# An audio-tower kernel: the second expert layer in quarters of the array, the third bias as fp16 products, and a new order of the work

## The chip, the cores and the metric

The kernel runs on one core of one Trainium2 chip. The metric is the device time of one execution in microseconds; the figure for the kernel before is the median of three runs.

## What is computed

The input x is (32, 750, 64). The reference, cut to what matters:

```python
y = depthwise_conv(x, taps=5, stride=2) + b             # (32, 375, 64)
yn = (y - mean) * rsqrt(var + 1e-3) * gamma + beta      # over time and channels of a batch
h = where(yn > 0, yn, alpha * yn)
h = h + attention(layernorm(h))                         # linear: k2 and q2 are normed squares
f = layernorm(h)
gates = softmax over the two largest of six router logits
h1 = relu(f @ w1[e] + b1[e]); h2 = relu(h1 @ w2[e] + b2[e])
out = h + sum over the two chosen e of gate[e] * (h2 @ w3[e] + b3[e])
```

All six experts are computed for every token; a gate of 0 takes out those that were not chosen.

## The kernel before

The 32 batches are worked in 16 pairs. A pair's two batches stand side by side on the 128 partitions as 2 x 64 channels with 375 times in the free dimension (written as NT = 3 tiles of TP = 125 times), or, where tokens are on partitions, as 125 partitions with 6 groups (3 tiles x 2 batches) of 64 channels.

It is a software pipeline written out by hand. Each engine has a function `step(s, slot, at_work)` whose body is the order of that engine's instructions. In step s it works on several pairs at once, one for each stage: `on0` is pair s, `on1` is pair s - 1, and so on to `on5`, pair s - 5; `begun` marks work of step 0 alone. Helper `steps` (L334) writes out steps 0 to 5 and 16 to 20 and loops over the rest, so there are 21 steps. Every hand-over is a semaphore (`Done`, or `Chain` for the setup), and an engine's queue is strictly in the order of the body, so an instruction that waits holds all that stands behind it. What step an engine is in is its own affair: VectorE can still be at the end of step s while TensorE has begun step s + 1.

The stages of a pair in the kernel before:

- on0: SyncE loads x two steps ahead (L360); TensorE transposes it in two halves (L475, L500) into bank bx; ScalarE copies them out and makes the first tap (L736, L748, L759); VectorE makes four further taps, each dependent on the one ahead (L978, L983, L988, L996), the statistics (L1001, L1016) and with two small TensorE products (L592, L613) and a power on GpSimd (L440) the scale and shift; ScalarE applies them (L827), VectorE makes the leaky relu (L1120), TensorE centres it (L690).
- on1: the first layer norm (L919 to L949 on VectorE, the power L417 on GpSimd), split into two fp16 parts (L753, L425), transposes (L541), keys and values (L566 to L582) in banks bk, queries (L605) in bx, their squares and fourth powers (ScalarE, L784 to L821), the norms (L670 for keys, L684 for queries: six fp32 passes each, against `tokens` or `batches` of WIDE = 100 columns, of which one or two are used), and the product of keys and values (L697).
- on2: attention (L482, L944), its sum with h on GpSimd (L422), the second layer norm (L966 to L993, L429), transposes (L598) and their copy on VectorE (L1026), the router (L622, L644), the choice of the two largest logits on VectorE by some twenty operations on 125 x 36 or 125 x 6 numbers, and the first products of the first expert layer.
- on3: the end of the gates (L903 to L922), their transpose (L487) and copy (L741), their store to DRAM (L401); the first expert layer and the first products of the second.
- on4: SyncE reads the gates back, each spread over 64 partitions (L380, L386; four transfers of 281 KB); the rest of the second expert layer and its gating, the third layer, the output's transposes (L630), the sum with the residual on VectorE (L1063).
- on5: SyncE stores the output (L397).

**The expert layers.** Experts are held in J = 3 couples: expert 2j on partitions 0 to 63, expert 2j + 1 on 64 to 127. Batch b has its own bank bh[b]. The first layer is two fp16 products (high and low part of the weights) per couple and batch (L491, L529, L558, L586, L635, L655), each with a relu on ScalarE into `e1`. The second layer is six fp32 products on the whole array, one per couple and batch: `w2` is block diagonal, 128 x 128, with zeros in the two other quarters (L507, L512, L522, L650, L677, L707). VectorE reads each from its bank, applies relu and bias as a maximum with -b2 and multiplies with the gates `gb` into `e2g` (L930, L937, L954, L960, L969, L1095). The six alternate between the two banks: while VectorE gates one batch, TensorE makes the product of the other.

The third layer sums over couples and writes batch 0 to partitions 0 to 63 and batch 1 to 64 to 127 of bank bt, so that its products use one half of the array's columns each (L549). Its bias and what the maximum left out are added by three fp32 products of `b3_mix` with the transposed gates (L552; two passes each, six in all):

```python
nc.tensor.matmul(bt[b * C:(b + 1) * C, 0:T], w3[:, j, :], e2g[:, slot, j, b * NT:(b + 1) * NT, :], ...)   # L549
nc.tensor.matmul(bt[:, j * TP:(j + 1) * TP], b3_mix[:, j, :, :]..., gateT[:, slot, :], ...)               # L552
```

**The setup** runs in step 0, spread over the engines: VectorE fills constants before it and, in `begun` blocks, makes `b2_of`, `b3_of`, `own_gate` (L1029 to L1041), folded weights and low parts (L1133 to L1148), `b_wide` and `b3_mix` (L1173, L1177). Ten transfers on SyncE bring weights (`weight_loads`, L367); in the kernel before the first taps of pair 0 stand ahead of VectorE's wait for all of them. FP32 products appear in the trace as two records each, fp16 products as one.

Of the kernel before, what the change touches and what calls it, by code (L numbers as in the profile page):

```python
# [6 lines left out]
F16 = mybir.dt.float16  # L7
ALU = mybir.AluOpType
# [5 lines left out]
EPS_DIV = 1e-7  # L14
# [24 lines left out]
def audio_tower(nc, x, w, const, out, E, H, RH, TAPS):  # L39
# [19 lines left out]
    BR1 = TAPS + 6 + 2 * J  # L59
    LG0, BN0 = 134, 180  # L60
    WIDE, KN0, AT0 = 100, 200, 304

    with ExitStack() as ctx:
# [6 lines left out]
        def sem(name):  # L70
# [25 lines left out]
        w3 = sb("w3", [128, J, C])  # L96
# [5 lines left out]
        own_row = sb("own_row", [128, G])  # L102
        b3_mix = sb("b3_mix", [128, NT, 2, C])
        b2_neg = sb("b2_neg", [128, J])
# [6 lines left out]
        b2 = cols[:, TAPS + 6 + J:TAPS + 6 + 2 * J]  # L111
# [45 lines left out]
        gateT = sb("gateT", [128, 2, TP])  # L157
        gb = sb("gb", [128, 2, J, 2, NT, TP])
# [20 lines left out]
        B3 = Chain(sem("third_bias"), "parts chosen mixed spread")  # L179
# [44 lines left out]
        KEYS_VALUES0 = Done(sem("keys_values0"))  # L224
        KEYS_VALUES1 = Done(sem("keys_values1"))
# [34 lines left out]
        EXP = Done(sem("exp"))  # L260
        RECIP_SUM = Done(sem("recip_sum"))
# [9 lines left out]
        ONE2 = Done(sem("one2"))  # L271
        GAP = Done(sem("gap"))
        EXP_GAP = Done(sem("exp_gap"))
        EXP_GAP_1 = Done(sem("exp_gap_1"))
        WEIGHT1 = Done(sem("weight1"))
# [3 lines left out]
        GATES_COPIED = Done(sem("gates_copied"))  # L279
        EXPERT1_PRODUCT_00 = Done(sem("expert1_product_00"))  # L280
# [6 lines left out]
        EXPERT1_RELU_11 = Done(sem("expert1_relu_11"))  # L287
# [4 lines left out]
        EXPERT2_PRODUCT_00 = Done(sem("expert2_product_00"))  # L292
        GATED_00 = Done(sem("gated_00"))
        EXPERT2_PRODUCT_01 = Done(sem("expert2_product_01"))
        GATED_01 = Done(sem("gated_01"))
        EXPERT2_PRODUCT_10 = Done(sem("expert2_product_10"))
        GATED_10 = Done(sem("gated_10"))
        EXPERT2_PRODUCT_11 = Done(sem("expert2_product_11"))
        GATED_11 = Done(sem("gated_11"))
        EXPERT2_PRODUCT_20 = Done(sem("expert2_product_20"))  # L300
        GATED_20 = Done(sem("gated_20"))
        EXPERT2_PRODUCT_21 = Done(sem("expert2_product_21"))
        GATED_21 = Done(sem("gated_21"))
# [11 lines left out]
            (w3[:, :, :], w["w3"]),  # L315
        ]
        FILLS = 22
# [35 lines left out]
        def _(sp):  # L353
# [16 lines left out]
            def step(s, slot, at_work):  # L370
                begun, on0, on1, on2, on3, on4, on5 = at_work
                p0, p1, p2, p3, p4, p5 = s, s - 1, s - 2, s - 3, s - 4, s - 5
                if begun:
                    sp.wait_ge(SET.sem, SET.at("low_bias", 0))
                    sp.dma_start(kv_bias[1:2, :, :], kv_lo[:, :, :]).then_inc(s_b, 16)
                if on4:
                    sp.wait_ge(gates_out[slot], moved(p4, slot, 1))
# [865 lines left out]
```

## Time and profile before

| | |
|---|---|
| median of 3 runs | 356.09 us (355.97 to 356.13) |
| the profiled execution's own time | 355.44 us |
| its span, first to last instruction | 353.7 us |
| mean granted TensorE clock | 0.984 |
| busy: TensorE products, weight loads | 306.7, 212.2 us |
| busy: VectorE, ScalarE, GpSimd | 273.1, 223.0, 176.7 us |
| moved by DMA | 29.02 MB |

The span holds one core's instructions; the execution's own time is 1.74 us longer. Ends of TensorE's products are modelled, so its distances from start to start say more than its durations. Operations of VectorE and ScalarE in a row overlap by some 0.08 to 0.1 us in the records when they do not depend on each other.

### The profile page before, as it was taken

The page shows a single profiled execution, that of the slowest core. Times are in us where ns is not written, and L with a number is a line of the kernel's source. Part 1 is how long each engine was busy: PE and PEld are TensorE (multiplying, and loading weights), DVE is VectorE, ACT ScalarE, POOL GpSimd, SP SyncE. Part 2 cuts the span into 40 slices and gives each one's busy share as a digit, 9 for nine tenths or more (in the row PEclk, how much of TensorE's full clock was granted, in tenths as well). Part 3 has the DMA queues.
Part 4 walks back from the last instruction along what each step waited for, and adds up shares of the span by engine and source line. Part 5 has one row for each costly group of instructions (what it writes and reads, how often), then busy time and mean ns, then how long its engine had stood idle before and what let it go on. Part 6 is the DMA issues. An engine that isn't in the chain of part 4 may idle for free.

```text
span 353.7 us, 6675 instructions
## 1 busy us (share of the span) xinstructions
PE 306.7 (87%) x2128; PEld 212.2 (60%) x2128; DVE 273.1 (77%) x952; ACT 223.0 (63%) x504; POOL 176.7 (50%) x181
## 2 busy tenths in 40 slices
PE   0355758699999999999999999999999999988774
PEld 0243647475857575757576767676767675655332
DVE  6475458689898989898989898989898988574541
ACT  2324365877777777777777777777777876644210
POOL 0013555656565747474747474747474757432000
PEclk9999978989999999999999999999999999999999
DMA  4303000344434353535352525262626141416330
GB/s 108 78 0 81 6 2 0 86 93 94 106 95 107 91 111 80 120 75 121 71 128 69 128 61 133 56 134 57 140 55 142 51 102 47 100 41 132 88 71 22
DMA packets 43897, 29.02 MB, mean 82 GB/s; under 512 B 26888, under 2 KB 43880, under 8 KB 43880
## 3 DMA queue, kind: packets, MB, share of 16 engines
q1 hardware_dynamic: 43736, 28.80, 35.6%
q8 instruction: 8, 0.13, 0.2%
q14 instruction: 9, 0.07, 0.1%
q10 hardware_dynamic: 144, 0.01, 0.0%
HBM read 25.44 MB, written 3.36 MB: 81 GB/s over the span
## 4 chain that ended last, share of the span: by engine, by line
PE 72%; DVE 14%; ACT 5%; SPq 3%; DMA 3%; issue 2%; POOL 0%; DVEq 0%; ACTq 0%; POOLq 0%
PE bt L549 9%; PE bt L482 4%; PE bt L552 4%; PE bs L684 3%; PE bs L670 3%; PE bx L690 3%; PE bh L522 3%; PE bs L697 3%; PE bh L677 3%; PE bh L507 3%; PE bh L650 2%; PE bh L707 2%; DVE e2g L954 2%; DMA gb<-spread_gates 2%; PE bs L644 2%
## 5 line engine op out<-in xcount | busy, mean ns | idle before, releaser
L549 PE MATMUL bt<-e2g,w 128*64 128x375 f32 x192 | 33.8, 486 | 2.2 <-DVE e2g L969 1.6
L429 POOL TENSOR_TENSOR ln<-ln,minus_half 125x6 f32<-125x6 f32 x16 | 25.3, 1584 | 12.1 <-DVE ln L975 12.1
L436 POOL TENSOR_TENSOR hv<-hc,v 125x384 f32<-125x384 f32 x16 | 15.0, 935 | 30.1 <-ACT v L798 30.1
L449 POOL TENSOR_TENSOR at<-at,minus_half 125x6 f32<-125x6 f32 x16 | 21.3, 1333 | 10.6 <-DVE at L1157 10.6
L446 POOL TENSOR_TENSOR kn<-kn,minus_half 128x1 f32<-128x1 f32 x16 | 9.7, 604 | 30.1 <-DVE kn L1114 30.1
L432 POOL TENSOR_TENSOR hl<-t,hl 125x384 f16<-125x384 f32 x16 | 14.6, 914 | 19.6 <-ACT hl L778 19.6
L417 POOL TENSOR_TENSOR ln<-ln,minus_half 125x6 f32<-125x6 f32 x16 | 21.3, 1331 | 4.5 <-DVE ln L927 4.4
L778 ACT ACTIVATE hl<-t 125x384 f16<-125x384 f32 x16 | 8.4, 523 | 22.5 <-DVE t L993 22.5
L549 PEld LDWEIGHTS bt<-e2g,w 128*64 128x64 f32 x192 | 12.3, 136 | 16.8 <-issue 11.0
L422 POOL TENSOR_TENSOR h<-hvb,att 125x384 f32<-125x384 f32 x16 | 18.3, 1143 | 5.9 <-DVE att L944 5.9
L440 POOL TENSOR_TENSOR bn<-bn,minus_half 128x1 f32<-128x1 f32 x16 | 8.9, 558 | 21.8 <-DVE bn L1049 21.8
L827 ACT ACTIVATE yn<-y,bn 128x375 f32<-128x375 f32 x16 | 14.3, 891 | 8.7 <-DVE bn L1087 8.7
L736 ACT ACTIVATE xT<-bx 128x375 f32<-128x375 f32 x16 | 13.7, 853 | 8.9 <-PE bx L475 8.9
L443 POOL TENSOR_TENSOR hvb<-hv,b_wide 125x384 f32<-125x384 f32 x16 | 19.2, 1199 | 0.1
L475 PE MATMUL bx<-const_in,x_in 125*128 125x125 f32 x48 | 8.7, 294 | 10.4 <-DMA x_in<-x_dram 7.7
L781 ACT ACTIVATE e_out<-bt 128x375 f32<-128x375 f32 x16 | 7.7, 484 | 15.7 <-PE bt L552 14.1
L552 PEld LDWEIGHTS bt<-gateT,b_mix 128*128 128x128 f32 x96 | 11.9, 191 | 9.3 <-issue 9.3
L425 POOL TENSOR_TENSOR hl<-t,hl 125x384 f16<-125x384 f32 x16 | 14.7, 917 | 5.5 <-ACT hl L753 5.5
L1063 DVE TENSOR_TENSOR y_out<-bt,y_out 125x384 f32<-125x384 f32 x16 | 8.8, 551 | 9.8 <-PE bt L630 9.8
L690 PE MATMUL bx<-centre_f,h 128*125 128x130 f32 x96 | 15.1, 298 | 1.2 <-DVE h L1120 1.2
L684 PEld LDWEIGHTS bs<-batches,q 128*125 128x125 f32 x96 | 12.3, 196 | 6.4 <-issue 6.4
L670 PE MATMUL bs<-tokens,k 125*128 125x100 f32 x96 | 14.4, 288 | 1.7 <-ACT k L814 1.7
(246 smaller groups left out, 1102.4 us busy)
## 6 DMA issues: line engine op xcount, KB each, us to landing
gb<-spread_gates SPq DMA_DIRECT2D x64, 281.2 KB, 5.0
x_in<-x_dram SPq DMA_DIRECT2D x64, 93.8 KB
out_dram<-y_out SPq DMA_DIRECT2D x32, 93.8 KB
spread_gates<-gateT SPq DMA_DIRECT2D x16, 17.6 KB
const_in<-squares_const SPq DMA_DIRECT2D x1, 192.0 KB, 2.5
stack<-stack_dram SPq DMA_DIRECT2D x1, 192.0 KB
w<-w_dram SPq DMA_DIRECT2D x1, 192.0 KB
stack<-stack_dram SPq DMA_DIRECT2D x1, 96.0 KB
```

Of the source, the lines that this page charges most:

```text
L417: nc.gpsimd.tensor_tensor(ln1[:, 1 - slot, 2, :], ln1[:, 1 - slot, 1, :], minus_half[0:TP, :], ALU.pow).then_inc(RSTD1.sem, 1)
L422: nc.gpsimd.tensor_tensor(h2[:, slot, :, :], hvb[:, slot, :, :], att[:, slot, :, 0:C], ALU.add).then_inc(H2.sem, 1)
L425: nc.gpsimd.tensor_tensor(hl1[:, 1 - slot, :, 1, :], t1[:, 1 - slot, :, :], hl1[:, 1 - slot, :, 0, :], ALU.subtract).then_inc(LOW1.sem, 1)
L429: nc.gpsimd.tensor_tensor(ln2[:, 2, :], ln2[:, 1, :], minus_half[0:TP, :], ALU.pow).then_inc(RSTD2.sem, 1)
L436: nc.gpsimd.tensor_tensor(hv[:, 1 - slot, :, :].rearrange("p (j b) c -> p j b c", j=NT), centred(hc[:, 1 - slot, :]), v[:, 1 - slot, :, :, ...
L443: nc.gpsimd.tensor_tensor(hvb[:, 1 - slot, :, :], hv[:, 1 - slot, :, :], b_wide[:, :, :], ALU.add)
L449: nc.gpsimd.tensor_tensor(at[:, 1, :], at[:, 0, :], minus_half[0:TP, :], ALU.pow).then_inc(Q_RLEN.sem, 1)
L549: nc.tensor.matmul(bt[b * C:(b + 1) * C, 0:T], w3[:, j, :], e2g[:, slot, j, b * NT:(b + 1) * NT, :], start=j == 0, stop=False, skip_group_ ...
L552: i = nc.tensor.matmul(bt[:, j * TP:(j + 1) * TP], b3_mix[:, j, :, :].rearrange("p b c -> p (b c)"), gateT[:, slot, :], start=False, stop= ...
L670: i = nc.tensor.matmul(bs[:, KN0:KN0 + WIDE], k4[:, 1 - slot, 2 * j:2 * j + 2, :].rearrange("p b c -> p (b c)"), tokens[:, :], start=j == ...
L684: i = nc.tensor.matmul(bs[0:TP, AT0 + 2 * j:AT0 + 2 * j + WIDE], q4[:, 1 - slot, j, :], batches[:, :], start=True, stop=True, skip_group_c ...
L690: i = nc.tensor.matmul(bx[0:TP, j * 130:(j + 1) * 130], h[:, slot, j, :], centre_f[:, :], start=True, stop=True)
```

## The change

- **Second expert layer.** The six products become three groups, `EXPERT2_PRODUCT_0`, `_1`, `_2`, one per couple for both batches. A group has four products on 64 rows and 64 columns, one for each quarter of the array. Batch 0 has its experts where they were; batch 1 has them crossed (expert 2j on partitions 64 to 127), so its `gb` halves, its bias `b2` and its `w3` come in the crossed order. VectorE's six gating operations stay, two behind each group.
- **Third bias.** The gates are split into fp16 high and low parts and stacked as high, low, high over 126 rows (`gate_parts`); they are transposed once more (`parts_turned`), and three fp16 products with `b3_parts` (high, high, low) replace the three fp32 ones. Added per pair: a ScalarE copy of 2 x 42 columns, a VectorE subtraction of 42, a fp16 transpose, a ScalarE copy of 128 x 125.
- **Widths.** `tokens` and `batches` have 64 columns, not 100.
- **Setup.** `w3` is loaded in both orders, `b2` in both: 15 weight transfers, not 10. `b2_of` and `b3_of` are filled three times over; VectorE waits for all weights and does this ahead of the first tap; two more operations make `b3_high` and `b3_parts`.
- **Order.** Every engine's body is reordered, and stages move: keys and values to the key product are on2 (were on1), the second layer norm's end, the router and the gates' choice are on3 (were on2), the gates' transposes, store and spread and the expert layers are on4 (couple 1 of batch 1 stays with its first product a step ahead, on3), and `EXPERT2_PRODUCT_2`, the third layer, the output's transposes and the residual sum are on5. On SyncE the order in a step is: loads of x, store of the gates, spread for batch 1, spread for batch 0, store of the output. On GpSimd it is: hl2, hv, hvb, copy to y_out, power of ln1, powers of kn and at, hl1, h2, power of bn, power of ln2.

The core of the diff:

```diff
-    WIDE, KN0, AT0 = 100, 200, 304
+    WIDE, KN0, AT0 = 64, 200, 304
...
-            (w3[:, :, :], w["w3"]),
+            (w3[:, 0, :, :], w["w3"]), (w3[0:C, 1, :, :], w["w3"][C:2 * C]),
+            (w3[C:2 * C, 1, :, :], w["w3"][0:C]), (b2[:, 0, :], w["cols"][:, B2:B2 + J]),
+            (b2[0:C, 1, :], w["cols"][C:2 * C, B2:B2 + J]),
+            (b2[C:2 * C, 1, :], w["cols"][0:C, B2:B2 + J]),
...
+                if on5:
+                    if worked(p5):
+                        pe.wait_ge(GATED_11.sem, GATED_11.at(p5))
+                    pe.sem_inc(carrier)
+                    for b, odd in ((0, 0), (0, 1), (1, 1), (1, 0)):
+                        rows, at_ = slice(C * odd, C * odd + C), slice(C * (odd ^ b), C * (odd ^ b) + C)
+                        i = nc.tensor.matmul(bh[b][at_, 0:T], w2[rows, 2, C * odd:C * odd + C],
+                                             e1[rows, 1 - slot, 2, b * NT:(b + 1) * NT, :], start=True, stop=True)
+                    i.then_inc(EXPERT2_PRODUCT_2.sem, 1)
...
-                        i = nc.tensor.matmul(bt[:, j * TP:(j + 1) * TP], b3_mix[:, j, :, :].rearrange("p b c -> p (b c)"),
-                                             gateT[:, slot, :], start=False, stop=True, skip_group_check=True)
+                        i = nc.tensor.matmul(bt[:, j * TP:(j + 1) * TP], b3_parts[:, j, :, :].rearrange("p b c -> p (b c)"),
+                                             parts_turned[:, 1 - slot, :], start=False, stop=True, skip_group_check=True)
...
+                if on4:
+                    pe.wait_ge(GATES_LOW.sem, GATES_LOW.at(p4))
+                    nc.tensor.transpose(bl[:, 0:TP], gate_parts[:, slot, :], ident16[0:TP, 0:TP]).then_inc(GATE_PARTS_TURNED.sem, 1)
...
+                    nc.scalar.activation(gate_parts[:, slot, 0:3 * ROWS].rearrange("p (c r) -> p c r", c=3)[:, 0::2, :],
+                                         gate[:, slot, 0:ROWS].unsqueeze(1).to_broadcast([TP, 2, ROWS]), ACT.Copy).then_inc(GATES_HIGH.sem, 1)
...
+                    nc.scalar.activation(parts_turned[:, slot, :], bl[:, 0:TP], ACT.Copy).then_inc(GATE_PARTS_COPIED.sem, 1)
...
+                if on3:
+                    dve.wait_ge(GATES_HIGH.sem, GATES_HIGH.at(p3))
+                    V.tensor_tensor(gate_parts[:, 1 - slot, ROWS:2 * ROWS], gate[:, 1 - slot, 0:ROWS], gate_parts[:, 1 - slot, 0:ROWS], ALU.subtract).then_inc(GATES_LOW.sem, 1)
```

The order in a step of the changed kernel (pair's stage in brackets), TensorE: x half 1 (0), variance (1), keys and values 0 (2), group 2 (5), keys and values 1 (2), gates' transpose (4), queries (2), third layer (5), parts' transpose (4), first layer 01 (4), x half 0 (0), query norm (2), l2 transposes (3), output transposes (5), centring (1), first layer 00 (4), router (3), key norm (2), first layer 21 and 20 (4), logits (3), first layer 11 (3) and 10 (4), key-value product (2), group 0 (4), mean (0), attention (2), l1 transposes (1), group 1 (4).

VectorE: l2 copy (3), residual (5), tap 1 (0), sum and variance of ln1 (1), tap 2 (0), key clamp (2), taps 3 and 4 (0), largest, shifted (3), t1 (1), marks (3), statistics (0), small gate steps (3) with the aggregate (0), gatings 00 and 01 (4), small steps (3, 0), attention's scaling (2), small steps (0, 3), gatings 10 and 11 (4), small steps (3, 0) with the sum of ln2 (2), gates' sum (3), gatings 21 and 20 (of the pair that is in on5 on TensorE), shift (0), key sum (1), gates' low part (3), small steps (1), t2 (2), reciprocal (1), leaky relu (0), key scaling and query clamp (1).

## Rows read from the trace of the kernel before

**Rows 1.** The page: the span, and the chain that ended last, by engine.

```profile
span 353.7 us, 6675 instructions
...
PE 72%; DVE 14%; ACT 5%; SPq 3%; DMA 3%; issue 2%; POOL 0%; DVEq 0%; ACTq 0%; POOLq 0%
```

**Rows 2.** Busy time in one steady step; the first line names the columns.

```profile
core 0: us, PE busy (x) PEld busy (x) DVE busy (x) ACT busy (x) POOL busy (x), PEclk, DMA share, GB/s
...
180.15:198.06 17.91, 17.76 (x133) 12.49 (x132) 15.78 (x56) 13.61 (x32) 10.96 (x11) 1.00 0.44 99
```

**Rows 3.** Chain that ended last, in time (start us, us): two openings, two L549.

```profile
26.72 0.88 PE bx L475 x3
...
277.32 0.32 PE bx L475 x3
...
300.00 2.11 PE bt L549 x12
...
318.13 2.11 PE bt L549 x12
```

**Rows 4.** TensorE in one step, in time: start us, us, then the operation.

```profile
181.88 0.61 PE L644 MATMUL bs<-wr,rh 128*125 128x18 f32 x4
182.34 0.88 PE L650 MATMUL bh<-e,w 128*128 128x375 f32 x2
183.26 0.33 PE L655 MATMUL bh<-l,stack_hi 128*128 128x375 f16 x1
...
189.53 0.80 PE L507 MATMUL bh<-e,w 128*128 128x375 f32 x2
190.17 0.79 PE L512 MATMUL bh<-e,w 128*128 128x375 f32 x2
191.03 0.90 PE L522 MATMUL bh<-e,w 128*128 128x375 f32 x2
...
192.64 2.11 PE L549 MATMUL bt<-e2g,w 128*64 128x375 f32 x12
194.68 0.93 PE L552 MATMUL bt<-gateT,b_mix 128*128 128x125 f32 x6
195.45 0.32 PE L558 MATMUL bh<-l,stack_hi 128*128 128x375 f16 x1
...
197.25 0.49 PE L598 MATMUL bl<-ident,hl 125*128 125x125 f16 x6
```

**Rows 5.** VectorE in the same step, in time: start us, us, operation.

```profile
191.00 0.61 DVE L960 SCALAR_TENSOR_TENSOR e2g<-bh,b_neg,gb 128x375 f32<-128x375 f32 x1
191.52 0.54 DVE L966 TENSOR_REDUCE ln<-sq 125x6 f32<-125x384 f32 x1
...
192.57 0.60 DVE L978 SCALAR_TENSOR_TENSOR y<-xT,cols,y 128x375 f32<-128x375 f32 x1
193.21 0.61 DVE L983 SCALAR_TENSOR_TENSOR y<-xT,cols,y 128x375 f32<-128x375 f32 x1
```

**Rows 6.** The first 26 us, SyncE, VectorE, TensorE, in time.

```profile
8.73 0.83 SPq L367 DMA_DIRECT2D w<-w_dram  x2
...
12.84 0.59 DVE L978 SCALAR_TENSOR_TENSOR y<-xT,cols,y 128x375 f32<-128x375 f32 x1
...
18.11 1.05 DVE L1033 COPY b_of<-cols 64x6 f32<-64x6 f32 x6
...
22.70 1.66 PE L690 MATMUL bx<-centre_f,h 128*125 128x130 f32 x6 [1.23 <-DVE h L1120]
```

**Rows 7.** The end of the chain that ended last: start us, us.

```profile
328.96 0.22 DVE gate L922
...
339.17 0.62 DVE e2g L1095
...
345.27 2.11 PE bt L549 x12
...
348.28 0.49 ACT e_out L781
```

More of the change, by code:

```diff
@@ L178, in audio_tower @@
         SET = Chain(sem("setup"), "vw vwc bq bqc mean scaled centred bias low_bias high low")
-        B3 = Chain(sem("third_bias"), "parts chosen mixed spread")
+        B3 = Chain(sem("third_bias"), "rows parts chosen mixed spread high parted")
         WR2 = Done(sem("wr2_laid"))
@@ new lines, in step @@
+                if on5:
+                    pe.wait_ge(THIRD_COPIED.sem, THIRD_COPIED.at(p5))
+                    for j in range(NT):
+                        i = nc.tensor.transpose(bt[0:TP, j * 128:(j + 1) * 128], e_out[:, 1 - slot, j, :], ident)
+                    i.then_inc(OUT_TURNED.sem, 1)
+                if on1:
+                    pe.wait_ge(PRELU.sem, PRELU.at(p1))
+                    if worked(p1 + 1):
+                        pe.wait_ge(X_COPIED0.sem, X_COPIED0.at(p1 + 1))
+                    for j in range(NT):
+                        i = nc.tensor.matmul(bx[0:TP, j * 130:(j + 1) * 130], h[:, 1 - slot, j, :], centre_f[:, :],
+                                             start=True, stop=True)
+                    i.then_inc(CENTRED1.sem, 1)
@@ new lines, in step @@
+                if on2:
+                    pe.wait_ge(K_FOURTH.sem, K_FOURTH.at(p2))
+                    if worked(p2):
+                        pe.wait_ge(Q_CLAMPED.sem, Q_CLAMPED.at(p2))
+                    for j in range(NT):
+                        i = nc.tensor.matmul(bs[:, KN0:KN0 + WIDE],
+                                             k4[:, slot, 2 * j:2 * j + 2, :].rearrange("p b c -> p (b c)"), tokens[:, :],
+                                             start=j == 0, stop=j == NT - 1, skip_group_check=True)
+                    i.then_inc(K_FOURTH_SUM.sem, 1)
@@ L702, in step @@
[L702 to L708 removed]
+                    if worked(p4):
+                        pe.wait_ge(GATED_01.sem, GATED_01.at(p4))
@@ L873, in _ @@
             V.memset(b3[32:33, :], 1.0)
-            V.memset(b3_of[32:33, 0:G], 1.0)
+            for part in range(3):
+                V.memset(b3_of[32:33, part * ROWS:part * ROWS + G], 1.0)
             V.memset(batches[0:C, 0:1], 1.0).then_inc(s_fill, 1)
```

1091 lines of the change are left out of this document (538 added, 553 removed).

## The prediction, made before the changed kernel ran

> **What bounds the kernel now.** I read the page first: the span is 353.7 us and the chain that ended last is TensorE for 72% [rows 1]. The stretches come next: in one steady step of 17.9 us TensorE is busy for 17.76 and VectorE for 15.78 [rows 2]. The opening transposes of step 1 and of step 15 are 250.6 us apart, which is 17.9 for each of 14 steps, so the ramp-up after step 0 already runs at the steady pace [rows 3]. The order of TensorE's instructions then shows what a step is made of. Because ends are modelled, I use only distances from start to start. A fp32 product of 375 columns on the whole array takes 0.64 (L507 to L512). L512, whose follower waits for a gating, takes 0.86 and L650 0.92, of which 0.64 is its own [rows 4]. These two waits are 0.5; with smaller ones that I estimate at 0.4 TensorE's own stream is 17.0. **TensorE bounds the steady steps**, and VectorE is 2.1 behind it [rows 2].
>
> **The second expert layer.** Today it is six products of 0.64 = 3.84 a step. The new code has three groups of four products on 64 rows and 64 columns. Is a quarter really independent? The nearest row is L549: its six products of 64 columns, alternating between the two column halves, take 2.04 in all where 6 x 0.64 would be 3.84 [rows 4]. So column halves run side by side, with 0.12 over. Row halves appear nowhere in the trace. Bounds for a group of four: 0.64 if all quarters overlap, 2.56 if none do. I take 0.64 + 0.12 = 0.76, because L549 is the same mechanism in one direction and came within 6% of perfect. Three groups give 2.28, a saving of 1.56.
>
> The trace says nothing of two row halves writing one bank, and here each group writes bh[0] from both row halves at once, and bh[1] too. The Trainium skill, TensorEngine Tiling (Array Packing), Restrictions and Gotchas, says that different row tiles cannot access the same PSUM bank simultaneously; by that this group would be partly serial. The Trainium skill, TensorE: Matmul & The Clock Gate, Part 3, asks for one bank per row group in each slice of partitions, and that this layout has. No row decides between them, so the first is a rival below.
>
> **The third bias.** L552 as six fp32 passes takes 0.77 (194.68 to 195.45). Three fp16 products replace it; a fp16 pass of this width costs at most 0.49/6 = 0.08 [rows 4]. That is 0.24, plus one more transpose of 0.08: a saving of 0.45. It adds two copies on ScalarE and one small subtraction on VectorE, 0.12 from start to start. ScalarE is busy 13.6 of 17.9 [rows 2], so its two copies hide while the step stays above 14.5. **WIDE from 100 to 64** I cost at nothing: four passes of 18 columns (L644) take 0.46, or 0.115 each, and the passes of L552 with 125 columns take 0.128, so such passes hardly follow their width [rows 4].
>
> TensorE's stream becomes 17.0 - 1.56 - 0.45 = 15.0. The e2g work on VectorE stays six operations.
>
> **The new order.** VectorE now comes first. Two independent operations of 0.6 follow at 0.52 (L960 to L966), two dependent ones at 0.64 (L978 to L983) [rows 5]. The new order sets other work between most dependent operations, which gives back about 0.12 at eight places, so 15.8 + 0.12 - 1.0 = 14.9 of pure VectorE work. Neither engine can reach it alone, because the new code goes round one ring. I walked it from the start of the third expert group (call it 0): VectorE does eight short operations and one reduction (1.3), then the two gatings of that group (1.1), so the third product starts at 2.4. TensorE takes 2.04 + 0.24 for it. Then come the parts' transpose, a first-layer product, three x transposes, the query norm and the six transposes of l2, held by ScalarE's chain of yn, q2, q4, e_out and the parts' copy: l2 is turned at 6.7. VectorE then has, up to the second group's gatings, l2's copy, the residual, four taps, a reduction, t1, the statistics, the attention scaling, two gatings and some fourteen short operations: 8.7. The second pair of gatings is 1.1. That is 16.5 before the next third group starts. A second path to the same first gating leads through DRAM. At the end of the trace the gates' sum and the first gating that needs the spread gates are 10.2 apart [rows 7]; with 0.5 for the gates' copy, which now stands behind the keys' squares on ScalarE, that is 10.7, where the ring leaves 10.4. So this path sets the step by 0.3: **a step of 16.8**, 1.1 less than now. Bounds: 15.9 if the short operations and the transfers fall well, 17.4 if each hand-over costs 0.1 more.
>
> SyncE's queue: the loads of x now go out ahead of the gates' store and their four spreads, not behind. They are issued once the residual of the step before is added, some 8 us before their transposes, so I give them no cost. The gates' path has the price above; in the last step nothing covers it, as today. On GpSimd all eleven operations remain (10.96 busy [rows 2]); the powers move behind hl2, hv, hvb and the copy of y_out, with the next reader about 1 us behind each.
>
> **Start and end.** VectorE now waits for all weights ahead of the first tap, and there are five more loads at 0.42 an issue (2.1), and twelve more small copies: six cost 1.05, so twelve 2.1. Of these 4.2 I take 2.8, since the weights' wait lies partly beside the transposes and copies of x; both ends (0 and 4.2) stay in the range. The first tap then stands at 15.6, and the first centring, 9.9 behind it now, at 28 with 2.4 of setup work (an estimate from the same rows, by the count of its small operations) moved ahead of it [rows 6]. In the new order that centring sits 7 us into step 1, so step 1 begins at about 21, not 26.72 [rows 3]. Each pair, however, takes longer through the pipe: the gates are summed 4.15 steps after the first transpose, now 3.1, and everything behind the second expert group has moved to a sixth stage. Four ramp steps at 17.0 and eleven at 16.8 bring step 16 to 274. Steps 16 to 18 lose the stages one by one. Today L549 comes 18.1 after its predecessor even with two stages gone (300.00 to 318.13) [rows 3], since chains set those steps; I take 15.5, 14.0 and 12.0, so step 19 begins at 315 and the last gates are summed at 318. The end behind them is 353.7 - 329.0 = 24.7 now [rows 7]. There the six alternating products and gatings take 339.17 to 345.27 = 6.1; three groups of 0.8 behind pairs of gatings of 1.15 leave about 5.3; the bias saves 0.6: 23.3. The span is 341. The profiled execution's own time was 355.44, 1.74 over its span, and the median of the runs is 0.65 above it: **343 us**.
>
> **Rivals.** *Two quarters at a time.* Each group then costs 1.4. VectorE waits for each group at two of three places: step 17.4 to 17.8, about 16 x 0.8 more: 356. For it: nothing in the trace shows row halves. *The bank serialises, the slower side.* A group goes out as (bh[0]), (bh[0] with the crossed bh[1]), (bh[1]): three turns of 0.64 and 0.12, 2.04 where two full products cost 1.28 now. TensorE's stream becomes 15.0 + 3 x 1.28 = 18.8, above the 17.9 of today, and with waits 19.3: 343 + 16 x 2.4 = 381. It decides from the point at which a group costs over about 1.6. Against it: L549's halves share one bank, bt, and overlap fully [rows 4], though from the same rows. (It is what the rule of the Trainium skill, TensorEngine Tiling (Array Packing), Restrictions and Gotchas, would do; no row here shows or denies it.) *The order gives it back.* The ring has ties: the second group's product is ready at the moment VectorE wants it, and the gates' path has no cover left. If such waits add 0.5 a step, it is 17.3 and the whole 351; from 0.8 a step (17.6) the sixth stage makes it no faster at all.
>
> **Chances.** Forecast 0.70 (332 to 352), two at a time 0.08, serial bank 0.08, order 0.14, of which a third is not faster. Over 0.2% (0.7 us, about what a measurement can tell from no change): faster 0.79, within it 0.04, slower 0.17 (two at a time is split between the last two). The forecast's own range reaches from steps of 16.0 to 17.4; up to 356 it takes in the order and most of the two-at-a-time case.
>
> **What would show it.** The four products of a group should start within some 0.02 of each other, and the next instruction that waits for nothing 0.7 to 0.8 behind; 1.3 or 2.0 is a rival. VectorE should be busy 14.9 to 15.5 of a step of 16.8, with its idle time ahead of l2's copy and the gatings, and TensorE idle ahead of the third product and the third group. The bias should take 0.2. The first tap should stand near 15.6 and the last gates near 318. VectorE may wait 0.3 for gb. A step of 17.6 or more, or a wait for gb of 1 us, would make the forecast wrong; so would a last part behind the gates over 25.

## The result, and the profile of the changed kernel

The changed kernel takes 362.99 us (median of 4 runs, 361.81 to 364.59), the kernel before 356.11. The ratio is 1.0197, with a 95% interval of 1.0172 to 1.0223: **about 2% slower**, where 343 us and faster was predicted. The profiled execution took 362.56 us, 1.8 over its span.

The page, first the span and the busy time, then the chain that ended last by engine and by line (cut to one line), then one of the costliest groups:

```profile
span 360.7 us, 7111 instructions
...
PE 284.7 (79%) x2288; PEld 189.6 (53%) x2288; DVE 262.8 (73%) x989; ACT 226.0 (63%) x536; POOL 177.7 (49%) x181
...
PE 40%; SPq 17%; DMA 13%; DVE 12%; ACT 7%; issue 6%; POOL 2%; DVEq 0%; POOLq 0%; ACTq 0%
...
L478 PE MATMUL bx<-const_in,x_in 125*128 125x125 f32 x48 | 9.8, 321 | 24.2 <-DMA x_in<-x_dram 24.2
```

Before, the chain was TensorE for 72% and SyncE's queue and the transfers for 3% each [rows 1]. Now they hold 17% and 13%, and the first instruction of a step, the transposes of x (L478, L475 before), waits for x. The stretches say the same: one late step, then a stretch and the end, both of which matter below.

```profile
core 0: us, PE busy (x) PEld busy (x) DVE busy (x) ACT busy (x) POOL busy (x), PEclk, DMA share, GB/s
233.99:251.64 17.65, 15.91 (x143) 10.84 (x143) 15.03 (x58) 14.03 (x34) 11.28 (x11) 1.00 0.44 99
120.00:140.00 20.00, 16.81 (x140) 10.95 (x138) 14.14 (x55) 13.30 (x32) 9.88 (x11) 0.91 0.40 94
340.00:360.70 20.70, 10.19 (x48) 3.01 (x46) 4.13 (x8) 2.63 (x5) 0.00 (x0) 0.70 0.15 36
```

This step takes 17.65 us where one took 17.91 [rows 2], but TensorE is now idle for 1.7 of it and VectorE for 2.6: neither bounds it. Not all steps are like it: by the starts of L478 the nine from 105.6 to 269.3 us take 18.2 in the mean, and three of them 19.28, 19.07 and 18.80. The chain that ended last, followed through this step, shows what bounds it (start us, us, what):

```profile
224.44 0.56 DVE y_out L945
...
226.17 0.30 SPq L368
...
228.27 1.68 SPq L368
...
230.13 3.81 DMA x_in<-x_dram
...
233.99 0.54 PE bx L478 x3
...
235.22 0.79 PE bh L504 x8
...
237.42 2.04 PE bt L534 x12
239.46 0.27 PE bt L537 x3
...
241.87 0.56 DVE y_out L945
...
247.68 3.91 DMA x_in<-x_dram
...
251.64 0.43 PE bx L478 x2
```

Read it as a ring. VectorE adds the residual (L945). SyncE, which waited for that in order to store the output, issues two stores (L408) and then, as its queue is strictly in order, the four loads of x. The transfer lands 3.81 behind the start of the fourth issue, TensorE makes the transposes of x that open the step, and behind them, in TensorE's own order, stand the last group of quarters (L504), the third product (L534) and the output's transposes, on which the next residual waits. From residual to load 1.7 us, from the first load's issue to the transposes 7.8 (226.17 to 233.99), from there to the residual 7.9: 17.4 from residual to residual. From opening to opening this step and its two neighbours take 17.60 to 17.68.

The new products do what was forecast. TensorE around them, in time:

```profile
235.15 0.86 PE L504 MATMUL bh<-e,w 64*64 64x375 f32 x8
235.94 0.38 PE L508 MATMUL bk<-kv_bias,ones 128*125 128x390 f16 x1
...
237.35 2.11 PE L534 MATMUL bt<-e2g,w 128*64 128x375 f32 x12
239.39 0.34 PE L537 MATMUL bt<-parts_turned,b_parts 128*128 128x125 f16 x3
239.57 0.22 PE L542 MATMUL bl<-ident,gate_parts 125*128 125x125 f16 x1
...
251.64 0.33 PE L478 MATMUL bx<-const_in,x_in 125*128 125x125 f32 x1 [1.47 <-DMA x_in<-x_dram]
```

A group of four occupies 0.79 from its start to that of L508. The bias takes 0.18 from its start to that of the parts' transpose (L542), and 0.27 on the chain.

At the start of the kernel after (SyncE, ScalarE and VectorE, in time):

```profile
10.73 1.73 SPq L375 DMA_DIRECT2D b<-cols_dram  x3
...
13.81 0.64 ACT L777 ACTIVATE wr<-wr_in 32x6 f32<-32x6 f32 x3 [4.38 <-DMA b<-cols_dram]
13.88 0.20 DVE L918 TENSOR_REDUCE low_part<-const_in 128x1 f32<-128x42 f32 x1 [7.00 <-DMA b<-cols_dram]
14.50 1.05 DVE L928 COPY b_of<-b 64x6 f32<-64x6 f32 x6
...
15.56 0.72 ACT L791 ACTIVATE y<-xT,cols 128x375 f32<-128x375 f32 x1
...
16.82 1.05 DVE L928 COPY b_of<-b 64x6 f32<-64x6 f32 x6
...
18.27 0.61 DVE L950 SCALAR_TENSOR_TENSOR y<-xT,cols,y 128x375 f32<-128x375 f32 x1
```

The second and third groups of six copies start at 15.66 and 16.82. VectorE's first tap stands at 18.27, not 12.84 [rows 6], the first centring (L586) at 31.18, and step 1 begins at 23.81.

At the end, in time: TensorE, and the sum of the last gates on VectorE (L1147), against 2.11 for the last L549 before [rows 7]:

```profile
332.31 0.86 PE L504 MATMUL bh<-e,w 64*64 64x375 f32 x8 [1.33 <-DVE e2g L1096]
332.76 0.21 DVE L1147 TENSOR_TENSOR gate<-rt 125x36 f32<-125x36 f32 x1
...
334.41 3.75 PE L534 MATMUL bt<-e2g,w 128*64 128x375 f32 x12 [0.98 <-DVE e2g L1157]
...
345.19 1.53 PE L713 MATMUL bh<-e,w 64*64 64x375 f32 x8 [1.33 <-DVE e2g L1046]
...
348.05 1.53 PE L504 MATMUL bh<-e,w 64*64 64x375 f32 x8 [1.33 <-DVE e2g L1096]
...
350.81 4.02 PE L534 MATMUL bt<-e2g,w 128*64 128x375 f32 x12 [1.24 <-DVE e2g L1157]
```

The same third product takes 4.02 here and 2.11 at 237.35, the same group 1.53 and 0.86. The granted clock of this stretch is 0.70 in the mean (the last of the stretches above): TensorE is at 1.2 GHz for part of it and at 2.4 GHz for the rest. The trace has it at 1.2 GHz from 334.7 to 338.1 and from 345.0 to 355.2.

So the theory going into the experiments: SyncE's order ties the loads of x to the residual and sets the step; freed of that, the step is the 16.5 of VectorE's ring, and the quarters and the bias are worth what was forecast. The rivals: the quarters or the order itself are at fault; or issue on SyncE costs by the count of transfers; and the end is lost to TensorE's clock.

### The profile page after: what moved, and what is told of

Read it like the earlier page. It is cut to its first block, busy times and chain, and to the rows that moved or that the text cites. A ratio compares the mean times of both kernels' runs of the same rounds, so it can differ in the third digit from the quotient of the medians.

```text
span 360.7 us, 7111 instructions
## 1 busy us (share of the span) xinstructions
PE 284.7 (79%) x2288; PEld 189.6 (53%) x2288; DVE 262.8 (73%) x989; ACT 226.0 (63%) x536; POOL 177.7 (49%) x181
## 4 chain that ended last, share of the span: by engine, by line
PE 40%; SPq 17%; DMA 13%; DVE 12%; ACT 7%; issue 6%; POOL 2%; DVEq 0%; POOLq 0%; ACTq 0%
SPq L368 13%; DMA x_in<-x_dram 12%; PE bt L534 10%; PE bh L504 4%; PE bs L562 2%; SPq L408 2%; PE bx L478 2%; SPq L375 2%; DVE y_out L945 2%; PE bx L586 1%; PE bk L508 1%; PE bt L537 1%; PE bx L527 1%; PE bx L555 1%; PE bx L528 1%
## 5 line engine op out<-in xcount | busy, mean ns | idle before, releaser
L534 PE MATMUL bt<-e2g,w 128*64 128x375 f32 x192 | 37.5, 529 | 2.9 <-DVE e2g L1157 2.9
L425 POOL TENSOR_TENSOR hl<-t,hl 125x384 f16<-125x384 f32 x16 | 17.8, 1112 | 36.3 <-ACT hl L767 36.3
L478 PE MATMUL bx<-const_in,x_in 125*128 125x125 f32 x48 | 9.8, 321 | 24.2 <-DMA x_in<-x_dram 24.2
L454 POOL TENSOR_TENSOR h<-hvb,att 125x384 f32<-125x384 f32 x16 | 14.9, 932 | 25.7 <-DVE att L1074 25.7
L447 POOL TENSOR_TENSOR at<-at,minus_half 125x6 f32<-125x6 f32 x16 | 24.8, 1552 | 0.0
L460 POOL TENSOR_TENSOR ln<-ln,minus_half 125x6 f32<-125x6 f32 x16 | 21.3, 1330 | 6.9 <-DVE ln L1136 6.9
L534 PEld LDWEIGHTS bt<-e2g,w 128*64 128x64 f32 x192 | 13.3, 146 | 21.6 <-issue 13.7
L478 PEld LDWEIGHTS bx<-const_in,x_in 125*128 125x128 f32 x48 | 5.8, 160 | 31.4 <-DMA x_in<-x_dram 23.7
L504 PE MATMUL bh<-e,w 64*64 64x375 f32 x128 | 15.2, 546 | 4.8 <-DVE e2g L1096 4.8
L1208 DVE TENSOR_SCALAR at<-bs 125x6 f32<-125x6 f32 x16 | 2.6, 165 | 20.7 <-PE bs L562 20.7
L586 PE MATMUL bx<-centre_f,h 128*125 128x130 f32 x96 | 15.7, 306 | 2.5 <-DVE h L1200 2.5
L670 PE MATMUL bs<-v,k 125*128 125x132 f32 x96 | 15.5, 300 | 2.1 <-DVE rt L986 1.3
L713 PE MATMUL bh<-e,w 64*64 64x375 f32 x128 | 14.4, 521 | 3.2 <-DVE e2g L1046 3.1
L945 DVE TENSOR_TENSOR y_out<-bt,y_out 125x384 f32<-125x384 f32 x16 | 8.8, 550 | 10.9 <-PE bt L579 10.9
L433 POOL TENSOR_TENSOR hvb<-hv,b_wide 125x384 f32<-125x384 f32 x16 | 16.1, 1004 | 1.3
L852 ACT ACTIVATE l<-bl 128x750 f16<-128x750 f16 x16 | 12.7, 796 | 5.5 <-PE bl L703 5.2
L670 PEld LDWEIGHTS bs<-v,k 125*128 125x128 f32 x96 | 12.7, 198 | 6.0 <-DVE rt L986 5.0
## 6 DMA issues: line engine op xcount, KB each, us to landing
spread_gates<-gateT SPq DMA_DIRECT2D x16, 17.6 KB
```

What stands on the lines that cost most here:

```text
L425: nc.gpsimd.tensor_tensor(hl2[:, 1 - slot, :, 1, :], t2[:, 1 - slot, :, :], hl2[:, 1 - slot, :, 0, :], ALU.subtract).then_inc(LOW2.sem, 1)
L433: nc.gpsimd.tensor_tensor(hvb[:, slot, :, :], hv[:, slot, :, :], b_wide[:, :, :], ALU.add)
L447: nc.gpsimd.tensor_tensor(at[:, 1, :], at[:, 0, :], minus_half[0:TP, :], ALU.pow).then_inc(Q_RLEN.sem, 1)
L460: nc.gpsimd.tensor_tensor(ln2[:, 2, :], ln2[:, 1, :], minus_half[0:TP, :], ALU.pow).then_inc(RSTD2.sem, 1)
L478: i = nc.tensor.transpose(bx[:, j * TP:(j + 1) * TP], x_in[:, slot, 3 + j, :, :].rearrange("p b c -> p (b c)"), ident[0:TP, 0:TP])
L504: i = nc.tensor.matmul(bh[b][at_, 0:T], w2[rows, 2, C * odd:C * odd + C], e1[rows, 1 - slot, 2, b * NT:(b + 1) * NT, :], start=True, stop= ...
```

## The experiments

All were timed in three rounds beside the kernel before, whose medians were 355.73 (the first four), 355.6 (the next four) and 354.9 (the last three). Ratios are against it.

### x loads ahead of the wait for the residual

SyncE's stores of the output move one step later, behind the loads:

```diff
-                p0, p1, p2, p3, p4, p5 = s, s - 1, s - 2, s - 3, s - 4, s - 5
+                p0, p4, p6 = s, s - 4, s - 6
                 if on0:
...
                         load(p0, slot)
+                if on6:
+                    sp.wait_ge(RESIDUAL_ADDED.sem, RESIDUAL_ADDED.at(p6))
+                    for b in range(2):
+                        sp.dma_start(out[...], y_out[:, slot, b, :, :]).then_inc(stored[slot], 16)
...
-                if on5:
-                    sp.wait_ge(RESIDUAL_ADDED.sem, RESIDUAL_ADDED.at(p5))
-                    for b in range(2):
-                        sp.dma_start(out[...], y_out[:, 1 - slot, b, :, :]).then_inc(stored[1 - slot], 16)
...
-            steps(sp, step)
+            steps(sp, step, 6)
```

> The changed kernel with one thing moved: on SyncE the loads of x for the next step stand ahead of the wait for the residual and the output's stores, not behind them. Theory one (the loads are a ring): in the changed kernel a step of 17.65 us runs residual sum, two stores and the first load's issue 1.7, four issues 3.9, landing 3.9, then TensorE from L478 to the output's transposes 7.8; with the loads ahead L478 no longer waits for them, the step falls to the next ring, 16.6 to 17.0, and the whole to 347 to 353. Theory two (VectorE's own ring is as long as that): nothing changes, 361 to 364, and another wait takes the place of the loads. Theory three (TensorE's lower clock in short stretches is what costs): the time falls by less than 4 us and the stretches at 1.2 GHz are still there.

Measured: 347.6 us (346.48 to 348.23), ratio 0.9771 [0.9739, 0.9803]. One move on SyncE turns 2% slower into 2.3% faster. From 120 us on the steps are 16.33 to 16.82; two ahead of that take 17.1. In most of them (from 136 to 189 us and from 203 us on) the chain that ended last no longer touches SyncE. Up to 136 us and once more around 195 us it still does, by another way: the gates' way to DRAM, then their spreads (L398, L407), which wait for it in SyncE's queue, then the loads behind them. One turn off SyncE (start us, us):

```profile
210.62 0.55 DVE y_out L945
211.17 0.86 DVE y L950
...
216.85 0.29 DVE e2g L1040
...
219.72 0.52 DVE e2g L1096
...
220.38 0.86 PE bh L504 x8
...
222.65 2.04 PE bt L534 x12
```

That is the ring walked in the prediction: l2's copy and the residual, taps, statistics, gatings, the third group, the third product. The waits for x are smaller but not gone. The waits of the kernel after in the stretch from 70 to 270 us (us in total, times, longest):

```profile
PEld bx L478 <- DMA x_in<-x_dram: 23.7, 11, 3.8
```

And those of the kernel with early loads:

```profile
PEld bx L478 <- DMA x_in<-x_dram: 9.4, 11, 1.6
```

### The quarters undone, with and without the early loads

Six products on the whole array again, with the experts of batch 1 not crossed over; the rest of the change stays:

```diff
-                    for b, odd in ((0, 0), (0, 1), (1, 1), (1, 0)):
-                        rows, at_ = slice(C * odd, C * odd + C), slice(C * (odd ^ b), C * (odd ^ b) + C)
-                        i = nc.tensor.matmul(bh[b][at_, 0:T], w2[rows, 2, C * odd:C * odd + C],
-                                             e1[rows, 1 - slot, 2, b * NT:(b + 1) * NT, :], start=True, stop=True)
+                    for b in range(2):
+                        i = nc.tensor.matmul(bh[b][:, 0:T], w2[:, 2, :],
+                                             e1[:, 1 - slot, 2, b * NT:(b + 1) * NT, :], start=True, stop=True)
```

With the early loads:

> e1 with the second expert layer as six products on the whole array again (two behind each other in each of the three groups; batch 1's experts uncrossed). If quarters really save 0.5 a group and all three groups lie on the ring, the step is 1.0 to 1.5 longer than that of e1 and the whole 16 to 24 us longer. If only one group is on it, 8. If TensorE has room, nothing.

Without them:

> The changed kernel as it stands, with the second expert layer as six products on the whole array again. If the ring through the loads of x holds the step, only the third group is on it (between L478 and the third product): 0.5 a step longer, 8 us in all, 371. If the quarters' groups were what makes the change slow (mode changes of the array, a bank), it is faster than 362.

Measured: 368.95 us (368.56 to 370.42), ratio 1.0391 [1.0359, 1.0423], with the early loads; 370.62 (368.19 to 374.27), ratio 1.0392 [1.0336, 1.0448], without. With the early loads the steps are 17.84 to 17.95, and each group of the second layer takes, in TensorE's order of time,

```profile
214.71 1.50 PE L503 MATMUL bh<-e,w 128*128 128x375 f32 x4 [0.30 <-DVE e2g L1093]
```

where the quarters take 0.86 by the same measure. The quarters are thus worth 21.3 us (368.95 - 347.6), some 1.4 a step, once x is out of the way, but 7.6 (370.62 - 362.99) in the order of the change. There the late steps are 18.1 against 17.65, as one of three groups lies on the ring through SyncE. Over the whole middle part even that is not seen: pair 15's transposes start at 267.9 with the quarters undone and at 269.3 in after, which has the three long steps. The two profiles differ behind that, by 100.7 to 91.4 us until the end. The quarters are not what made the kernel slower.

### The bias as fp32 again

```diff
-                        b3_parts[:, j, :, :].rearrange("p b c -> p (b c)"), parts_turned[:, 1 - slot, :]
+                        b3_mix[:, j, :, :].rearrange("p b c -> p (b c)"), gateT[:, 1 - slot, :]
```

The parts are still made, turned and copied, so only the product's price is measured, beside the early loads.

> e1 with the bias as three fp32 products of b3_mix with the transposed gates again; the fp16 parts are still made and transposed but not used. The bias takes 0.77 for 0.27; if the third product is on the ring, the step is 0.5 longer and the whole 8 us; if the ring is VectorE alone, under 2 us.

Measured: 354.56 us (353.6 to 358.49, 10 runs), ratio 0.9984 [0.995, 1.0018]; every steady step is 16.95. Against the early loads alone that is 7.0 us, or 0.45 a step (16.95 - 16.5): the saving that was forecast for TensorE's stream, and here all of it counts, as the product lies on the ring between the third product and the residual.

### x loads another step ahead

SyncE now works on the gates of pair s - 5 behind the loads of pair s, so that the loads run a step further ahead.

> e1 with the loads of x yet a step's worth earlier: SyncE works the gates' store and spreads and the output's stores one step later in its own count, so the loads of pair s + 1 go out behind the output's stores of step s - 1, where the changed kernel had those of pair s. In e1 L478 still waits for x in places (11.9 us in twelve steps) and the longest chain still runs through SyncE. If that wait is on the ring, the step falls from 16.47 to some 16.2 and the whole by 2 to 4 us, to 344 to 346. If VectorE's ring is what holds e1, less than 1 us, 347.

Measured: 347.08 us (344.7 to 348.77), ratio 0.9767 [0.9714, 0.982]. No wait for x is left in the steady steps, which are 16.36 to 16.59 from 86 us on, and the chain that ended last is off SyncE in all of them. Against the early loads alone the time is the same within the intervals: most of the 9.4 us of small waits lay beside VectorE's ring (in the profiles the eleven steps to pair 15 take 1.6 us less).

### A shorter set-up

On top of that, eighteen small copies of `b2_of` become six that write all three parts at once:

```diff
-                    for part in range(3):
-                        here = slice(part * ROWS + G, part * ROWS + ROWS)
-                        for e in range(E):
-                            half = slice(C * (e % 2), C * (e % 2) + C)
-                            V.tensor_copy(b2_of[half, e // 2, here]..., ...to_broadcast([C, 2, NT]))
+                    for e in range(E):
+                        half = slice(C * (e % 2), C * (e % 2) + C)
+                        V.tensor_copy(b2_of[half, e // 2, 0:3 * ROWS]..., ...to_broadcast([C, 3, 2, NT]))
```

> e5 with the eighteen small copies that lay out b2_of in the setup made in six, each over all three parts. Twelve copies of 0.175 us stand ahead of the first tap on VectorE, which the chain of the first pair needs: 2.1 us less than e5 if that chain sets the start, nothing if the weights' transfers set it.

Measured: 342.51 us (341.88 to 343.89), ratio 0.9617 [0.9585, 0.9648]. Step 1 begins at 22.0 us instead of 24.0. VectorE's first tap starts at 16.49, right behind ScalarE's, which ends at 16.45, so still shorter copies would give nothing. The medians differ by 4.6, the profiled spans (342.1 and 342.9) by 0.8, as the profiled run of the version above was the fastest of its four (344.7). The trace accounts for 2.0 at the start; the rest of the medians' difference is not explained.

### Filler products ahead of the late groups

To the early loads alone, six fp16 products into bank bx that nobody reads are added ahead of each group's and the third product's wait, in the last steps only:

```diff
+                if isinstance(s, int) and s >= 18:
+                    for _ in range(6):
+                        nc.tensor.matmul(bx[:, 0:T], stack_hi[:, 0:128], stack_hi[:, 0:T], start=True, stop=True)
                 if on5:
```

> e1 with six fp16 products that nothing reads (into bank bx, which is free by then) ahead of each expert group and of the third product in steps 18 to 20, where TensorE waits 1.2 to 1.3 us for two gatings. In e1 the granted clock falls to 1.2 GHz in three stretches behind 300 us, and the last three third products take 3.6 to 4.0 us for 2.0 and four of the groups 1.5 for 0.85. Theory: the clock falls because TensorE now idles between short groups; with the fillers the last two third products take 2.0 and the whole is 4 to 7 us shorter than e1. Rival: the clock does not follow that idle time, and the fillers change nothing or cost up to 1 us.

Measured: 344.02 us (342.47 to 345.72), ratio 0.966 [0.9609, 0.9711], against 0.9771 without: 3.6 us, a little under the 4 to 7 expected. In the profiles the part from pair 15's transposes to the end is 6.0 us shorter (87.9 for 93.9); the steps ahead of it happened to take 3.1 longer. The last three third products with early loads alone (TensorE in time):

```profile
302.89 3.58 PE L534 MATMUL bt<-e2g,w 128*64 128x375 f32 x12 [0.72 <-DVE e2g L1157]
...
319.45 3.83 PE L534 MATMUL bt<-e2g,w 128*64 128x375 f32 x12 [0.84 <-DVE e2g L1157]
...
335.93 4.02 PE L534 MATMUL bt<-e2g,w 128*64 128x375 f32 x12 [1.24 <-DVE e2g L1157]
```

The same three with the fillers:

```profile
305.82 2.11 PE L540 MATMUL bt<-e2g,w 128*64 128x375 f32 x12
...
320.24 2.11 PE L540 MATMUL bt<-e2g,w 128*64 128x375 f32 x12
...
334.99 2.11 PE L540 MATMUL bt<-e2g,w 128*64 128x375 f32 x12 [0.18 <-DVE e2g L1166]
```

Added work makes the kernel faster: the granted clock stays at its upper level, but for one stretch from 327.8 and one at the very end. That the long products at the end were TensorE's clock, and not a wait for data, is thereby shown.

### All three together

> e5, e6's setup and e7's fillers together. If the three savings are separate, their sum: 337 to 343.

Measured: 338.84 us (338.41 to 340.06), ratio 0.953 [0.9495, 0.9565]. **This beats both kernels: 4.7% under the kernel before.** The last third product takes 2.11 at 328.79, and the part behind the sum of the last gates (313.3, span 336.7) is 23.4.

### x as two transfers in place of four

In the kernel after, with SyncE's order as it was:

```diff
-                for part in range(2):
-                    for b in range(2):
-                        j = slice(part * NX // 2, (part + 1) * NX // 2)
-                        sp.dma_start(x_in[:, slot, j, b, :], ...[:, j, :]).then_inc(x_ready[slot][part], 16)
+                for b in range(2):
+                    sp.dma_start(x_in[:, slot, :, b, :], ...).then_inc(x_ready[slot][1], 16)
...
-                    pe.wait_ge(x_ready[slot][0], loaded(p0, slot))
```

> The kernel after, with SyncE in the same order, but each pair of batches loaded by two transfers in place of four, each of twice the size. The ring that I read in the kernel after is residual, stores and loads issued on SyncE (about 5.7 us, of which the four loads take 4.5), landing (3.9), products and residual (7.9). If the issue time goes by the count of transfers, the two loads issue in some 2.3 us, a step loses 2 us and the time falls to 335 to 345 us or as far as VectorE's ring of 16.5 a step allows, some 350. If it goes by the amount (rows described), the loads still take some 4.5 us, the first products get no part of x earlier, and the time stays within 2 us of 363. If the transfers themselves set it, landing grows and the time stays too.

Measured: 366.82 us (364.1 to 368.1), ratio 1.0358 [1.0315, 1.04], even slower than after. In the chain (start us, us):

```profile
226.38 0.85 SPq L366
227.43 6.66 DMA x_in<-x_dram
234.14 0.54 PE bx L476 x3
```

The chain names the queue for less and the transfer for more, but from the first issue to the transposes it is 7.76 (226.38 to 234.14), as in after (7.82), and in the queue's own rows the two loads take 3.70 where four took 4.79. The count of transfers is not what costs: two or four bring the same 375 KB in the same time. (In this chain the second issue lies inside the 6.66 named as transfer, which runs from its start to the landing.) The expectation of no change within 2 us held less well: 1.6% over after by the ratios. Its steps around 180 to 216 us are up to 19.5, with stretches at the lower clock; why there are more of these is open.

The same edit on the combined kernel:

> The combined kernel with the x loads as two transfers per pair. There the loads are issued a step ahead and nothing waits for them, so by my theory (VectorE's ring bounds it at 16.5) the time stays within 1 us of 338.8. If SyncE's issue time still delayed the gates' transfers, it would fall by up to 4 us.

Measured: 340.03 us (339.55 to 341.04), ratio 0.96 [0.9564, 0.9636], with steps of 16.34 to 16.60, as the combined kernel has from 101 us on. Where the loads are hidden, their form does not matter.

### WIDE back at 100

> All changes of the earlier combined kernel (x loads two ahead, short set-up copies, filler products), with WIDE back at 100. The prediction priced WIDE at nothing. If the width of these fp32 norm products does not matter, or they lie beside VectorE's ring, the time is within 1 us of 338.8. If each product costs 36 more columns for 24 passes a step, about 0.36 us a step on TensorE, and TensorE is again close to the bound, it is up to 6 us more.

Measured: 338.73 us (337.65 to 339.61), ratio 0.9543 [0.9508, 0.9579], and steps of 16.39 to 16.61 where they were 16.34 to 16.60: nothing, as priced.

## Why the prediction was wrong, point by point

**What bounded the kernel before, and the quarters.** Right. A group of four costs 0.79 where 0.76 was taken, and the three are worth some 1.4 us of a step that VectorE's ring sets, where 1.56 was taken for TensorE's stream. In the trace of the early-loads kernel the first passes of one group's four products start at 203.728, 203.734, 203.741 and 203.748 us, the second passes at 204.093, 204.100, 204.107 and 204.113: all four quarters run at once, two row halves into bh[0] and two into bh[1]. The rivals "two quarters at a time" (1.4) and "the bank serialises" (over 1.6, 381 us) are out. The Trainium skill, TensorEngine Tiling (Array Packing), Restrictions and Gotchas, says that different row tiles cannot access one bank simultaneously; by that the four starts could not lie within 0.02 us, and the measurement decides. The layout differs in that the two row halves write different partitions of the bank; no run here has them in the same ones. The other page that the prediction names is the Trainium skill, TensorE: Matmul & The Clock Gate; there it is the section Why this matters for your kernels that has one bank per row group in each slice of partitions. This layout keeps to that, and the four starts agree with it.

**Third bias and WIDE.** Right: from start to start 0.18 for the products and 0.06 for the transpose (L542 to L544), against 0.24 + 0.08; 0.45 saved a step, and 0 for WIDE.

**VectorE next, its ring 16.5.** Right, but only once x is loaded early: 16.34 to 16.60 in the combined kernel. The 0.3 for the gates' way through DRAM was not to be seen; VectorE waits for no gb in these steps.

**SyncE's queue: the step that failed.** The prediction had "They are issued once the residual of the step before is added, some 8 us before their transposes, so I give them no cost." The place and the distance were right. From the residual to the transposes there are 9.8 us (241.87 to 251.64), from the first issue 7.6 to 7.8. What was missing is the length of the transfer, 7.6 to 7.8 from the first issue to the landing, which is just that distance: nothing hides it. The row was in the trace of the kernel before, in SyncE's queue in time:

```profile
193.53 5.33 SPq L360 DMA_DIRECT2D x_in<-x_dram  x4
```

Issue alone took 5.33 us, the fourth from 198.13 on; with 3.8 from there to the landing, as in after, I estimate 8.4 for the whole. These loads are of the pair whose transposes open the next step at 205.56, one step ahead and not two, and had 12 us, so no row there shows a wait. "Some 8 us" ahead is no margin at all. The Trainium skill, Perfetto Trace Analysis, DMA Instruction — HWDGE (DVE, Sync), says that the row of such an issue ends with the sequencer's part and that the movement of the data is not in it. The trace agrees: the row of the fourth issue runs from 230.13 to 230.95, and L478 starts at 233.99. The second half of the omission was to take the residual as given: it depends on the third product, which stands behind the transposes of x in TensorE's order, so lateness doesn't die out but closes a ring. Two of the prediction's own signs of being wrong came: a step of 17.6 or more, and a last part over 25.

**Start.** Mis-sized: 2.8 was taken, between 0 and 4.2. VectorE's first tap moved by 5.4 (12.84 to 18.27), outside both ends. The prediction counted VectorE's work alone, but ScalarE too now waits for the last small weight, 4.38 us until 13.81, ahead of its second copy of x and its own first tap. That tap, which VectorE's continue, was before

```profile
11.36 0.72 ACT L759 ACTIVATE y<-xT,cols 128x375 f32<-128x375 f32 x1
```

and ends at 16.28 in after instead of 12.08: 4.2 later. VectorE's copies lie beside that until 16.28 and hold its tap for 2.0 more (0.8 before); that 2.0 is what the shorter set-up took back. Step 1 began at 23.8, not 21.

**End.** Mis-sized too: 23.3 was forecast behind the sum of the last gates, 27.9 measured in after (332.8 to 360.7) and 23.4 in the combined kernel with its fillers. The term that was not thought of is the clock. It falls to 1.2 GHz for part of the drain (granted clock 0.70 over the last 20.7 us), where it stood at 0.97 from 333 us on before. The shorter products alone do not explain it. With the six products on the whole array again, in the order of the change without early loads, the last 20.7 us and the last third product are:

```profile
347.90:368.60 20.70, 11.86 (x30) 4.61 (x28) 3.93 (x7) 0.48 (x1) 0.00 (x0) 0.64 0.06 18
...
358.74 4.02 PE L533 MATMUL bt<-e2g,w 128*64 128x375 f32 x12 [1.22 <-DVE e2g L1154]
```

What these drains share is that TensorE waits 1.2 to 1.5 us for gatings ahead of the last two groups and of the third product; with these waits filled by products the clock stayed up. With early loads and full products the last 20.7 us have 0.91, so the length of the products may add to it; why the drain of the kernel before kept 0.97 stays open. The Trainium skill, TensorE: Matmul & The Clock Gate, HAM oscillation — how this bites in real kernels, describes short bursts of products with waits between them that each start at half clock. The trace agrees in part: in after the groups at 330.12 and 332.31 take 0.86, those at 345.19 and 348.05 take 1.53. By the rows at both levels a third product at the lower one costs 1.9 more.

**The sum.** This table takes the span apart (us; the last gates are dated by the start of their sum, L1147 in after, as in the forecast).

| | step 1 begins | last gates | part behind | span |
|---|---|---|---|---|
| predicted | 21 | 318 | 23.3 | 341 |
| after | 23.8 | 332.8 | 27.9 | 360.7 |
| x two ahead | 24.0 | 314.4 | 28.5 | 342.9 |
| combined | 22.3 | 313.3 | 23.4 | 336.7 |

The 19.7 us between forecast and after are 18.4 for the loads of x (332.8 - 314.4), 4.6 for the end, and 2.8 for the start; against these the steps were better than forecast, by 6.4 (318 + 2.8 - 314.4). That makes 19.4, and 0.3 is rounding. The 6.4 is itself a difference of two misses. With x two ahead, steps 1 to 14 take 226.7 us where 236 was forecast (the first three are 14.84, 15.17 and 15.84, not 17.0), and from there to the last gates it is 63.8 where 61 was.

Against the kernel before, the middle of the kernel was gained and the drain lost: the transposes of pair 15 start at 269.3 us in after and at 277.2 before, but from there to the end it is 91.4 us against 76.5, as each pair passes one stage more. The forecast had 84 for it (341 - 257); the combined kernel has 87.4.

The 18.4 are not the steady ring alone, as after has its three long steps. In the first, of 19.28, the four issues of x took 6.65 us (from 115.17 on) at the upper clock, and TensorE waited 3.12 for x at 124.84. Behind that wait, from 126.5 to 129.9, the clock was at 1.2 GHz, in the second long step, of 19.07. So there the wait came first. The kernel with x two ahead, which has no such waits, has no stretch at the lower clock between 64 and 313 us; but the kernel with full products and no early loads, which waits for x too (1.4 at most), has none between 64 and 350, and no run separates the two costs.

**The rival "the order gives it back"** had the right size of step (from 17.6 no faster at all; 17.65 measured), but not the mechanism: it named ties at the second group and at the gates' way, and neither waited. Its chance of 0.14 was too small, since the change moves SyncE's largest transfer behind a wait.

## What to carry to other kernels

When a load is moved in a queue, price it from its first issue to its landing, not by its place: the issues up to the start of the last one (here 3.7 to 4.6 us for four) and the landing behind that start (3.8 to 3.9) must fit in the gap to the first reader. Then ask what the instruction ahead of it waits for, and whether that depends on the reader; if so, it is a ring, and its length is the step. In an in-order queue, put the loads ahead of the wait for a result, even at the cost of a later store.

## What the runs showed of the hardware beyond that

- Four fp32 products of 64 x 64 in the four quarters cost 0.79 us together, 375 columns each; by the length of their rows it is 0.86, where two on the whole array take 1.50.
- TensorE's granted clock fell in the drain of the new order, with quarters (0.70 over the last 20.7 us) as with products on the whole array (0.64): a third product took 4.02 us at 335.93 and 2.11 at 334.99 with unread products ahead of it, and the ratio to the kernel before fell from 0.9771 to 0.966.
- Merging four loads into two of twice the size left the way from first issue to first reader at 7.8 us.
- The same four issues of x held SyncE's queue for 4.0 to 6.65 us in after's steps, and one single issue for 3.27.
